# A fused decoder kernel: value products with probabilities as weights, norms and the gate tail on GpSimd, the cell residual summed in PSUM

### What is the reference?

```python
def norm(x):  return (x - mean(x)) / sqrt(var(x) + eps)

def attention(q, k, v):                     # 16 or 8 heads of 8 or 16 columns
    p = softmax(einsum("qhd,khd->hqk", q, k) / sqrt(dh))
    return einsum("hqk,khd->qhd", p, v)     # causal: p is set to 0 above the diagonal first

# experts
topv, topi = top_k(x @ Wg.T, 2);  w = softmax(topv)
comb = sum_k one_hot(topi[k], 8) * w[k]
out = sum_e comb[:, e] * ((silu(x @ W1[e].T + b1[e]) * (x @ W2[e].T + b2[e])) @ W3[e].T + b3[e])

# cell step c: three edges, each an affine map of an earlier node times a weight
node[c + 1] = edge_q * ew[c, 0] + act_w[c] * (attention(eq @ Wq, ek @ Wk, ev @ Wv) @ Wo)
```

### Which lines change?

- Value products of all attentions but the causal one: the probabilities (keys x tokens) are the weights and the values with their column of ones (9 or 17 columns) move, so that the result has tokens on partitions. The copy by ScalarE and the turning `turn_v` are gone there, and VectorE divides straight from the bank.
- The norms, and the gate's index copy, softmax and combination, go from VectorE to GpSimd.
- The cell's edge product and its output product are summed in one PSUM bank, with the edge and node weights multiplied into the matrices once at the start; ScalarE reads the sum out (before: a ScalarE copy of the edge and a VectorE multiply and add).
- The query (and second cross attention's key and value) evictions go from VectorE to ScalarE; the value bias of that attention is folded into a later bias.
- In the sum over experts each VectorE step waits for the step that it depends on, not for the one ahead of it.
- The scheduler has new times, a model of when each PSUM bank comes free, a limit of two convolution jobs ahead, urgencies, and other cuts of the slots. So the order of all engines is another one.

```diff
-        yield ("turn_v", a, 1)
+        if a.causal:
+            yield ("turn_v", a, 1)
...
-        pe = 0.09 * what.heads * (2 if what.causal else 1)
-        return ("pe", 0, pe), ("act", pe + 0.2, 0.55 if what.heads == 16 else 0.35)
+    if kind == "pv":
+        return {0: (("pe", 0, 1.6), ("dve", 1.8, 0.56)), 1: (("pe", 0, 1.6), ("act", 2.0, 0.6))}.get(
+            what.n, (("pe", 0, 0.8), ("dve", 1.0, 0.52)))
...
     if kind == "norm":
-        return ("dve", 0, 0.45),
+        return ("pool", 0, 0.35),
...
 HOP = 0.2
-URGENCY = dict()
+PE_ITEM = 0.08
+CONV_AHEAD = 2
+URGENCY = dict(conv=-40, conv_silu=-20, project=20, experts_down=40, turn_o=20, experts_up=-20, lin2=10, mask=-5, turn_v=-20)
...
-SPLIT = [INDEX[at] for at in (("qkv", CELLS[5]), ("qkv", CELLS[4]), ("qkv", CELLS[3]), ("qkv", CELLS[1]))]
+SPLIT = [INDEX[at] for at in (("qkv", CELLS[1]), ("qkv", CELLS[0]), ("own_out", None), ("qkv", SELF1))]
...
+            if kind == "conv" and sum(q != "z" and sequences[q][j][0] == kind for q, j in held) >= CONV_AHEAD:
+                return None
...
+                    elif kind == "pv" and not a.causal:
+                        b = claim((kind, n, s))
+                        for j in range(a.groups):
+                            wait_read(pe, ("probs", n, s, j))
+                            for h in range(a.per_group * j, a.per_group * (j + 1)):
+                                ins = mm(b[:, h * (a.dh + 1):(h + 1) * (a.dh + 1)], probs(s, h)[0:a.keys, 0, :],
+                                         values(s, a)[0:a.keys, h, :])
+                        filled(ins, (kind, n, s))
                     elif kind == "pv":
...
-                                    ins = mm(to, values(s, a)[0:a.keys, h, :], probs(s, h)[0:a.keys, 0, :])
...
                     elif kind == "project":
                         b = claim((kind, n, s))
+                        if a.cell is not None:
+                            mm(b[:, 0:TOK], cell_w[:, CELL_W["edge"], a.cell, :], source, stop=False)
                         wait_read(pe, ("turn_o", n, s))
...
-                            filled(mm(b[:, 0:TOK], cell_w[:, CELL_W["o"], a.cell, :], attn_T(s, a)), (kind, n, s))
+                            ins = mm(b[:, 0:TOK], cell_w[:, CELL_W["o"], a.cell, :], attn_T(s, a), start=False)
+                        filled(ins, (kind, n, s))
...
+                    if kind == "norm":
+                        dst = {"x4": x_4[s], "xa": x_a[s], "x6": y[:, s, :]}.get(what, x_N[:, s, :])
+                        pool.wait_ge(rstd_ready[s], body.stats_count(s, what))
+                        pool.tensor_scalar(dst, y[:, s, :], mv[:, s, 0:1], rstd[:, s, 1:2], ALU.subtract,
+                                           ALU.mult).then_inc(x_norm[s], 1)
...
-                    elif kind == "turn_v":
+                    elif kind == "pv":
                         job = (kind, n, s)
                         b = arrived(dve, job)
-                        both = b[:, 0:a.rounds * P].rearrange("p (h c) -> p h c", c=32)
+                        both = b[:, 0:a.heads * (a.dh + 1)].rearrange("p (h c) -> p h c", c=a.dh + 1)
                         link(dve.reciprocal(inv[:, s, 0:a.heads], both[:, :, a.dh]))
```

More of the change, by code:

```diff
@@ L102 @@
 COL_COLS = 0
-for _name, _n in (("z_bias", 2), ("D", 2), ("conv_b", M_XBC // P), ("taps", TAPS * (M_XBC // P)), ("bq0", 4), ("bk0", 1), ("sav", 1), ("bq2", 2), ("bk2", 1),
+for _name, _n in (("z_bias", 2), ("D", 2), ("conv_b", M_XBC // P), ("taps", TAPS * (M_XBC // P)), ("bq0", 4), ("bk0", 1), ("sav", 1), ("bq2", 2), ("bk2", 1), ("bv2", 1),
                   ("lin1", 4), ("g1", 1), ("b1", 1), ("g2", 1), ("b2", 1), ("be", 3 * NODES), ("e1", EXPERTS * FT), ("e2", EXPERTS * FT)):
@@ L122, in attention @@
         yield ("scores", a, 1)
-        if a.cell is not None:
-            yield ("edges", a, 2)
-        yield ("turn_m", a, 2 if a.cell is not None else 1)
+        yield ("turn_m", a, 1)
         yield ("probs", a, 1)
@@ L216, in engine_times @@
[L216 to L219, removed]
+    residual = ("dve", 0.49, 0.83), ("pool", 0.5, 0.85)
+    wide = what is CROSS0 or what is SELF1
+    if kind == "qkv":
+        if what.cell is not None:
+            return ("pe", 0, 0.86), ("act", 1.09, 1.05)
+        return {0: (("pe", 0, 1.3), ("act", 0.65, 1.05), ("dve", 0.8, 0.6)),
+                1: (("pe", 0, 1.3), ("act", 1.09, 0.93)), 2: (("pe", 0, 0.86), ("act", 1.09, 1.05))}[what.n]
@@ new lines, in engine_times @@
+    if kind == "scores":
+        return {0: (("pe", 0, 1.7), ("dve", 2.09, 2.35)), 1: (("pe", 0, 0.8), ("dve", 1.16, 2.48))}.get(
+            what.n, (("pe", 0, 0.42), ("dve", 0.71, 1.37)))
+    if kind == "probs":
+        return {0: (("pe", 0, 1.65), ("act", 2.05, 2.42)), 1: (("pe", 0, 1.65), ("act", 2.05, 2.06))}.get(
+            what.n, (("pe", 0, 0.85), ("act", 1.17, 1.21)))
+    if kind == "pv":
+        return {0: (("pe", 0, 1.6), ("dve", 1.8, 0.56)), 1: (("pe", 0, 1.6), ("act", 2.0, 0.6))}.get(
+            what.n, (("pe", 0, 0.8), ("dve", 1.0, 0.52)))
@@ new lines, in engine_times @@
+    if kind == "turn_v":
+        if what is SELF1:
+            return ("pe", 0, 0.42), ("dve", 0.64, 1.45), ("pool", 1.55, 0.85)
+        return (("pe", 0, 0.42), ("dve", 0.64, 0.56)) if wide else (("pe", 0, 0.2), ("dve", 0.42, 0.52))
+    if kind == "project":
+        return (("pe", 0, 0.25), ("act", 0.5, 0.38)) if what.cell is not None else (("pe", 0, 0.15), *residual)
+    if kind == "causal_p":
+        return ("pool", 0, 1.27), ("pool", 1.27, 1.27), ("pool", 1.27, 1.27), ("pool", 1.27, 1.27)
@@ L245, in engine_times @@
[L245 to L250, removed]
+        "dt": (("pe", 0, 0.5), ("act", 1.0, 2.0), ("dve", 2.1, 0.25)),
+        "z": (("act", 0, 1.1), ("pool", 1.14, 1.53)),
@@ new lines, in engine_times @@
+        "cum": (("pe", 0, 0.2), ("dve", 0.5, 1.3)),
+        "turn_xs": (("pe", 0, 0.2), ("act", 0.45, 0.37)),
+        "ssd": (("pe", 0, 2.4), ("act", 0.86, 1.26), ("dve", 1.74, 1.28)),
+        "ssd_out": (("pe", 0, 0.43),),
+        "gated": (("dve", 0, 1.2),),
+        "mixer_out": (("pe", 0, 0.35), ("dve", 0.75, 0.83), ("pool", 0.92, 0.86)),
+        "turn_m": (("pe", 0, 0.1), ("act", 0.31, 0.27)),
+        "turn_o": (("pe", 0, 0.1), ("act", 0.31, 0.27)),
+        "turn_comb": (("pe", 0, 0.1), ("act", 0.31, 0.27)),
@@ new lines, in engine_times @@
+        "mask": (("pool", 0, 1.17),),
+        "gate": (("pe", 0, 0.1), ("dve", 0.4, 0.7), ("pool", 0.75, 0.6)),
+        "gates": (("act", 0, 0.23), ("pool", 0.25, 2.2)),
+        "experts_up": (("pe", 0, 1.75), ("act", 1.09, 1.8), ("pool", 1.9, 2.62), ("dve", 2.75, 1.12)),
+        "experts_down": (("pe", 0, 3.9), ("dve", 1.9, 3.9), ("pool", 3.9, 0.86)),
+        "own_out": (("pe", 0, 0.15), *residual),
+        "lin1": (("pe", 0, 0.87), ("act", 1.2, 1.13)),
+        "lin2": (("pe", 0, 0.87), ("dve", 1.24, 1.22), ("pool", 0.92, 1.0)),
@@ L251, in engine_times @@
+        "add_x4": (("dve", 0, 0.9), ("pool", 0.98, 0.85)),
+        "turn_node": (("pe", 0, 0.1), ("dve", 0.47, 0.87), ("pool", 0.6, 0.87)),
+        "add_x5": (("dve", 0, 0.9), ("pool", 0.98, 0.85)),
     }[kind]
@@ L281, in psum_jobs, with bank_use @@
         yield ("down", s, 1)
+def bank_use(kind, what):
+    if kind == "scores":
+        return [(0.0, 1, (j + 1) / 4) for j in range(4)]
+    if kind == "probs":
+        return [(0.1 * j, 1, (j + 1) / 4) for j in range(4)]
+    if kind == "qkv" and what is CROSS0:
+        return (0.0, 1, 1.0), (0.86, 2, 1.0)
+    if kind == "qkv" and what is SELF1:
+        return (0.0, 1, 0.5), (0.86, 1, 1.0)
+    if kind == "conv":
+        return (0.0, 2 if what == 0 else 3, 1.0),
+    if kind in ("mixer_out", "own_out", "lin2", "gate") or (kind == "project" and what.cell is None):
+        return (0.0, 1, 0.4),
+    if kind == "turn_v":
+        return (0.0, 1, 0.4 if what is SELF1 else 1.0),
+    return dict(ssd=((0.0, 1, 0.5), (0.7, 1, 1.0), (1.4, 2, 0.5), (1.4, 2, 1.0)),
+                experts_up=((0.0, 1, 0.65), (0.87, 3, 1.0)),
+                experts_down=((0.0, 1, 0.1), (0.1, 1, 0.5), (2.0, 1, 0.85))).get(kind, ((0.0, 1, 1.0),))
 HOP = 0.2
-URGENCY = dict()
+PE_ITEM = 0.08
+CONV_AHEAD = 2
+URGENCY = dict(conv=-40, conv_silu=-20, project=20, experts_down=40, turn_o=20, experts_up=-20, lin2=10, mask=-5, turn_v=-20)
 ITEMS = list(chain())
 INDEX = {item[:2]: k for k, item in enumerate(ITEMS)}
-SPLIT = [INDEX[at] for at in (("qkv", CELLS[5]), ("qkv", CELLS[4]), ("qkv", CELLS[3]), ("qkv", CELLS[1]))]
+SPLIT = [INDEX[at] for at in (("qkv", CELLS[1]), ("qkv", CELLS[0]), ("own_out", None), ("qkv", SELF1))]
 STATS_IN = {("mixer_out", None): "x1", ("project", CROSS0): "x2", ("experts_down", None): "x3",
@@ L303, in schedule @@
 def schedule(sequences):
-    parts = [[engine_times(kind, what) for kind, what, _ in items] for items in sequences]
+    parts = [[tuple((e, w, t + (PE_ITEM if e == "pe" else 0.0)) for e, w, t in engine_times(kind, what))
```

(142 more changed lines are left out.)

107 lines of the change are left out of this document (28 added, 79 removed).

### What does the profiler show before the change?

How to read it: one execution, slowest core, us unless ns; L and a number is a source line. 1 busy time by engine, 2 the same in 40 slices (tenths; PEclk the granted TensorE clock), 3 DMA queues, 4 the chain that set the end, 5 groups by cost and what they waited for, 6 DMA issues and landing times. The chain is left out here.

```text
span 7781.6 us, 193874 instructions
## 1 busy us (share of the span) xinstructions
PE 6379.5 (82%) x74849; PEld 5147.4 (66%) x74849; DVE 5004.7 (64%) x16662; ACT 4207.2 (54%) x12033; POOL 3232.9 (42%) x4040
## 2 busy tenths in 40 slices
PE   5888888888788887888878788787887878878788
PEld 4766666666676666766667666676666766667666
DVE  6667476674765748667485664856657566575664
ACT  4465464654646556465564655546555464554645
POOL 4525245252542525435254352543525435254351
PEclk8989989899898998989989898898998989989899
DMA  1000000000000000000000000000000000000000
GB/s 76 2 7 2 5 4 2 7 2 5 4 2 7 2 6 3 2 7 2 6 3 2 7 2 6 3 2 7 2 6 3 2 7 2 6 3 2 7 2 3
DMA packets 57260, 44.21 MB, mean 6 GB/s; under 512 B 30328, under 2 KB 55296, under 8 KB 55680
## 3 DMA queue, kind: packets, MB, share of 16 engines
q1 hardware_dynamic: 56320, 31.29, 1.4%
HBM read 27.07 MB, written 4.19 MB: 4 GB/s over the span
## 5 line engine op out<-in xcount | busy, mean ns | idle before, releaser
L794 PE MATMUL bank<-big 32*128 32x128 f32 (+7 forms) x20006 | 1557.9, 341 | 483.4 <-DVE big L1508 147.3
L1508 DVE SCALAR_TENSOR_TENSOR big<-bank,cols,big 128x127 f32<-128x127 f32 (+2 forms) x6144 | 1614.8, 341 | 156.7 <-ACT big L1159 152.8
L794 PEld LDWEIGHTS bank<-big 32*128 32x128 f32 (+3 forms) x20006 | 1002.3, 193 | 817.7 <-issue 323.9
L1353 POOL TENSOR_TENSOR tanh_v<-tanh_v,big 128x512 f32<-128x512 f32 x768 | 976.6, 1272 | 1165.9 <-ACT tanh_v L1170 797.6
L1598 DVE TENSOR_REDUCE top_score<-bank 128x2 f32<-128x256 f32 (+3 forms) x2304 | 939.5, 471 | 620.0 <-PE bank L794 617.7
L1354 POOL TENSOR_TENSOR big<-tanh_v,big 128x512 f32<-128x512 f32 x768 | 976.0, 1271 | 60.2
L1312 POOL TENSOR_SCALAR rstd<-mv 128x1 f32<-128x1 f32 x640 | 149.6, 234 | 2048.8 <-DVE mv L1455 1161.3
L1245 ACT ACTIVATE big<-bank 128x256 f32<-128x256 f32 (+2 forms) x2048 | 675.3, 417 | 468.4 <-PE bank L794 467.5
L1159 ACT ACTIVATE big<-bank,cols 128x128 f32<-128x128 f32 x2048 | 762.3, 474 | 288.7 <-PE bank L794 282.5
L794 PE MATMUL bank<-big,cell_w 128*128 128x128 f32 x3840 | 701.5, 308 | 213.2 <-issue 65.2
L794 PE MATMUL bank<-x_in_T,in_w 128*128 128x128 f32 x4608 | 724.6, 311 | 122.4 <-DVE big L1508 90.2
(11 more groups left out here) (175 smaller groups left out, 11137.0 us busy)
## 6 DMA issues: line engine op xcount, KB each, us to landing
x_in_T<-in_x_T SPq DMA_DIRECT2D x64, 64.0 KB, 3.0
big<-in_prep SPq DMA_DIRECT2D x1, 4096.0 KB
x_N<-in_x SPq DMA_DIRECT2D x64, 64.0 KB, 1.9
out_x<-y SPq DMA_DIRECT2D x64, 64.0 KB, 1.6
ctx_T<-in_ctx_T SPq DMA_DIRECT2D x64, 60.0 KB, 2.8
in_w<-in_w_in SPq DMA_DIRECT2D x1, 2320.0 KB
up_w<-in_up SPq DMA_DIRECT2D x1, 2048.0 KB
misc_w<-in_misc SPq DMA_DIRECT2D x1, 1860.0 KB
```

What stands on the lines that cost most here:

```text
L794: return pe.matmul(o, lhsT, rhs, start=start, stop=stop, skip_group_check=True)
L1353: link(pool.tensor_tensor(th, th, u, ALU.mult))
L1508: ins = dve.scalar_tensor_tensor(out=v[:, t, back:], in0=b[:, t * P:(t + 1) * P - back], scalar=col("taps", TAPS * ch + TAPS - 1 - back), ...
```

### How long did it take before?

| | |
|---|---|
| median of three runs | 7784.73 us (7782.29 to 7790.88) |
| profiled execution, its own time | 7783.42 us |
| its span in the trace | 7781.6 us |
| TensorE matmul busy | 6379.5 us, 82%, 74849 instructions |
| TensorE weight loads busy | 5147.4 us, 66% |
| VectorE busy | 5004.7 us, 64%, 16662 instructions |
| ScalarE busy | 4207.2 us, 54%, 12033 instructions |
| GpSimd busy | 3232.9 us, 42%, 4040 instructions |
| granted TensorE clock, mean | 0.902 of full speed |

### What was expected?

It took no single engine as the bound: TensorE, busy 82%, has most work, but four interleaved chains of dependent steps fight for engines. Sum: 7785 + 200 - 130 - 400 = 7455 us, range 7000 to 7900.

### What happened to the run time?

The edit cost 4.6% of the run time.

The kernel after the change takes 8151.68 us (8137.55 to 8155.47, four runs) against 7787.81 us for the kernel before (four runs beside it), a ratio of 1.0461 (95% interval 1.0441 to 1.048). It is 364 us slower.

What follows compares the result with a forecast made beforehand.

Steps and rivals of the forecast that it cites:

- TensorE's work rises by 364 us: On TensorE, non-causal value products: 968 us for the new instructions, less 388 for old products and 216 for turnings.
- I let 200 of it reach the end: Of TensorE's 364 us of added work, 200 us were to lengthen the kernel, since the chains leave holes.
- the shorter attention chains: Each attention chain loses a copy and a turning, about 1.2 us; seven a sequence, 16 trips, about 130 us gained.
- VectorE's relief and the new order, 400 us: Less VectorE work and an order computed from new times and splits gain 400 us, estimated from conv waits and idle time.
- The strongest way to slower, 8100 us: TensorE's weight loads put all 364 us on the path and the new order gives nothing back; slower had chance 0.24.
- GpSimd can take the norms: GpSimd, busy 42%, has room for the norms, which took VectorE 141.8 us in the larger of their two groups.

### Why was the prediction wrong?

The main cause of the measured outcome: the new value products, which load 128 float32 weight columns to move 9 or 17, cost 809 us (with them alone undone the kernel takes 7342.35 us), and 593 us of that go by TensorE's granted clock, which falls right behind such products: with the same weight loads and order, but 102 or 99 columns moved, the kernel takes 7559.11 us in place of 8151.68, at a mean clock of 0.936 in place of 0.853. In one trip read from the trace the clock fell to half 18 times, 12 of them right behind such products, against 9 and 2 with more columns moved. The rest of the change gains 452 us (7342.35 against 7794.78 us for the kernel before in those runs), so that some 360 us are lost in all.

Point by point:

- "TensorE's work rises by 364 us": too small. The prediction took the difference between a load of 128 weight columns and one of 17, 105 ns, as the price of a product instruction. At full clock a batch of 16 took 1.79 to 1.89 us from its start to the start of the next group, 0.11 to 0.12 us an instruction, so the price was near, with some luck: the difference of two loads' spans need not be the spacing of instructions. The Trainium skill, TensorE: Matmul & The Clock Gate, section LDWEIGHTS (loading the stationary operand), gives a load's time as about its columns / 1.2 in ns, from which 107 ns for 128 columns is an estimate; the spacing in the trace is near it, while the mean span that the rows give for one load is longer, 219 ns. In busy time, by which the prediction counted the old products, the 9216 instructions took 1346.3 us, 146 ns each, part of them at half clock, and still 1201.8 us, 130 ns each, when wider moves kept the clock up. Less the old products (380.9 us, where the prediction had about 388) and the turnings that went (264.4 - 38.5 = 226 us) the rise is about 739 us, and about 595 us with the wider moves.
- "I let 200 of it reach the end", a little over half of that rise: this is the step that failed, by the clock that it left out. Every term was taken at the clock of the kernel before, 0.902; the products brought it down to 0.853. For the products and the shorter attention chains together the prediction had 200 - 130 = 70 us, and 809 us were measured. The 593 us of the clock were in no term. The other 217 us (7559 - 7342) are also more than 70, and they are a low figure, since the wider products lift the clock to 0.936, above the 0.912 of the kernel with the products undone. With the new products alone put into the kernel before, moved wide, the clock was 0.901 and the kernel took 8293.93 us, 499 us longer than before, with TensorE busy 538 us longer. So the rise of TensorE's work and the share of it that reached the end were too small even at the clock of the kernel before. (The chains, too, are eight a sequence and not seven, 154 us by the prediction's own working.)
- "VectorE's relief and the new order, 400 us": the size was about right, for the sum of causes that the prediction did not tell apart. All but the products gained 452 us. TensorE's wait for the conv taps fell from 376.6 to 93.0 us. With the old cuts of the slots in the kernel after it takes 8525 us, so the new cuts alone are worth 373 us there, at a clock of 0.853 in place of 0.816.
- "The strongest way to slower, 8100 us" (all 364 us reach the end and nothing is gained, which adds up to 8149 us): the time came out close to it by luck, not in that way. It needed the order to give nothing back; the order gave back more than was forecast, and the products cost more than twice the 364 us.
- "GpSimd can take the norms": one takes 815 ns there and took 443 on VectorE, and TensorE waits 162.8 us in all for them. This was not tried by itself; the rest of the change gains with it inside.

The Trainium skill, TensorE: Matmul & The Clock Gate, section HAM oscillation — how this bites in real kernels, puts the fall of the clock down to gaps in which TensorE is idle. By that rule the clock would have stayed up behind these products, and the change would have ended near the 7559 us of the wider ones, as an estimate. The trace agrees for the kernel before, where all 13 falls in one trip came behind stretches with TensorE idle in part. It differs here: the clock fell at 2499.0 us with TensorE busy without a gap since 2494 us, and was 0.50 in the 11 us from 2500 in which the profile has TensorE busy for 11.00 us.

What stays open: how the 217 us that the clock leaves divide into the loads' own time, the chains and the order, as the kernel with the products undone has another order; and what a scheduler would gain that is told 1.9 us for a batch of 16 products in place of 0.8, which was not tried. That more columns keep the clock up is shown; what the chip counts to set it is not.

### What carries over to other kernels?

Before an operand is made the weights so that a later turning can go, count the columns that each weight load then serves: in float32 products of 17 columns, each with a load of 128, followed each other in 0.11 to 0.12 us at full clock, and those of 102 columns hardly more slowly. Price the clock beside the work: compare the granted clock of stretches where the new instruction stands in batches, and where the clock falls with TensorE busy, move more columns under the same load, or shorten the load: with bf16 operands, whose lower bits are lost, the same order took 6978 us, less than the 7342 us with the products undone. A change that bundles a good order with a bad product should be taken apart; here undoing the product alone gives a kernel that is 5.8% faster than before.

### What did the runs show of the hardware that was not expected?

- A busy TensorE can be granted half clock, the 1.2 GHz of its two levels: 0.50 over 11 us at 11.00 us busy, behind a batch of products that moved 17 columns for each load of 128; with 102 columns for each load the same stretch had 1.00.
- 16 products with 102 columns took 1.93 to 2.03 us, those with 17 columns 1.86 to 1.96 us at full clock: the columns moved were hidden behind the load of the next weights on the same rows of the array. In the 1.86 us batch the loads run from 2486.00 us for 1.87 us and the products from 2486.11 us for 1.86 us.
- In bf16 the 9216 float32 instructions become 4608, and their time fell from 1346.3 to 212 us, 46 ns each in place of 146 (130 in float32 with the clock kept up by wider moves).
